# Half of the shared experts' units placed behind every third routed pair, VectorE's numbering of the second half cut in pieces, expert numbers loaded for four pairs

## The chip, the cores and the metric

One NeuronCore of a Trainium2 chip runs the whole program as a single launch. The metric is the device time of one execution in microseconds (us). Before the change it is 1398.61 us, the median of 3 runs (1395.99 to 1402.76). TensorE (PE) multiplies, VectorE (DVE) and ScalarE (ACT) do elementwise work and reductions, GpSimd (POOL) issues the indirect DMAs here, and SyncE (SP) issues the plain ones. Every engine has its own instruction queue, worked off in order; the engines meet only through semaphores.

## The reference, cut to what matters

The program computes two transformer layers on an input of 4 x 1024 tokens with 128 channels; each of the four sublayers is followed by a residual and a layer norm. The change touches only the second sublayer, a mixture of 14 routed and 2 shared experts, of which every token gets both shared experts and its two best routed ones:

```python
gates = jax.nn.softmax(xf @ router_w, axis=-1)
top_v, top_i = jax.lax.top_k(gates, TOP_K)
masked = jnp.zeros_like(gates).at[jnp.arange(N)[:, None], top_i].set(top_v)
masked = masked / (masked.sum(axis=-1, keepdims=True) + EPS)
routed = jax.vmap(lambda rw_, W1_, W2_: _ffn(xf, rw_, W1_, W2_))(rms_w, w1, w2)
routed_out = jnp.einsum('end,ne->nd', routed, masked)
shared = jax.vmap(lambda rw_, W1_, W2_: _ffn(xf, rw_, W1_, W2_))(rms_w_s, w1_s, w2_s).sum(0)
return (routed_out + shared).reshape(B, T, D)
```

`_ffn` is an RMS norm, a matmul from 128 to 256 channels, a silu, and a matmul from 256 back to 128.

## The kernel before

The 4096 tokens are 32 tiles of 128, in 8 chunks of 4 tiles and in two halves (groups) of 16 tiles. The stage `stage_experts` works in units, numbered u.

**Dense units** 0 to 15 are the two shared experts (8 chunks each). **Routed units** 16 to 61 are 46 pairs n (23 for each half): a pair is two tiles of 128 slots, and each tile belongs to one expert, which only the data decide. A unit goes through five steps on three engines:

- PE `up_dense` or `up_rows`: 6 matmuls of 512 columns, or 12 of 128 columns, into one of two buffers `up_ps`.
- ACT `silu` (L1168, L1175), then `keep_high` (L1184, L1189), which keeps an f16 high part.
- DVE `keep_low` (L1257, L1265), which keeps the f16 low part.
- PE `down_dense` (24 matmuls) or `down_rows` (12) into one of two buffers `down_ps`.
- DVE `add_dense` (L1279) adds a dense result to the activations; ACT `keep_sums` (L1197) copies a routed one out, and SP stores it to DRAM.

In its iteration u PE does the step up for unit u + 2 and then the step down for unit u. Before a pair can go up, its rows must be there: POOL scatters every token's row twice to DRAM, in expert order (`send_rows`, L974, 32 indirect DMAs per half); SP loads them in order (`load_rows`, L933, first when all 32 of a half have landed); PE transposes them (`turn_rows`, L1051, for pair u + 3 in iteration u); DVE copies them out of PSUM (`keep_rows`, L1289). A pair's two expert numbers are read by PE's sequencer from SBUF into registers and checked against their bounds (`load_experts`, L1060). Each matmul of a routed unit then has an address worked out from such a register.

Which slot a token gets needs a chain on DVE for each half: the two picks (`take_two`, L607 to L617), counts by expert (PE's `rank`), slots (`number_slots`, L748 to L761), the experts of the tiles (`number_experts`, L768 to L772) and their scales (`scale_tiles`, L776 to L781). DVE also makes the low parts of the 16 experts' weights (`lower_weights`, L1313 and L1316, from high parts that ACT makes in `halve_weights`), and `set_gates` (L792 to L802) after ACT's `exponents` (L1223 to L1225). In the kernel before all of it stands between the dense units, and the pairs start only when `rank` of both halves, both halves' slots and `set_gates` are done. PE's first routed step up also waits for all 16 experts' weights.

When all pairs of a half are stored, POOL fetches their sums back per token (`fetch_sums`, L985, a ring of 8 buffers), and DVE adds them (`join`, L1300): those of the first half two at a time behind the pairs of the second, those of the second half after the last pair. Then comes the norm, and the next stage begins.

Of the kernel before, what the change touches and what calls it, by code (L numbers as in the profile page):

```python
# [19 lines left out]
ALU = mybir.AluOpType  # L20
# [580 lines left out]
def take_two(dve, chain, r, d, part, shifted, second_ready, both_ready):  # L601
# [3 lines left out]
    first_pick, second_pick = d.pick[:, 0, at, :], d.pick[:, 1, at, :]  # L605
# [6 lines left out]
    dve.tensor_reduce(r.second[:, at], left, AX.X, ALU.max).then_inc(second_ready, 1)  # L612
    dve.wait_ge(second_ready, part + 1)
# [94 lines left out]
UNITS_ALL = DENSE + GROUPS * PAIRS_IN  # L708
ROW_RING, FETCH_RING = 4, 8
# [6 lines left out]
class Dispatch:  # L716


    def __init__(self, s):
# [14 lines left out]
        self.passed = s.sb("passed", [P, SLOT_TILES, ROUTED])  # L734
        self.weighed = s.sb("weighed", [P, SLOT_TILES, ROUTED])
# [6 lines left out]
def number_slots(dve, chain, d, rank_ps, g, slot_ready):  # L742


    ranks = rank_ps[:, 0:GROUP * ROUTED].rearrange("p (t e) -> p t e", e=ROUTED)
# [8 lines left out]
    chain(dve.tensor_tensor(d.begin[:, :], source[:, at], d.count[:, at], ALU.subtract))  # L754
    chain(dve.scalar_tensor_tensor(out=d.place[:, :, :], in0=d.begin[:, :].unsqueeze(1).to_broadcast([P, GROUP, ROUTED]),
# [6 lines left out]
    return source[:, at]  # L762


def number_experts(dve, chain, d, g, ends, expert_ready):
# [39 lines left out]
def stage_experts(nc, a, act, moe, w_all):  # L805
# [6 lines left out]
    with ExitStack() as ctx:  # L812
# [60 lines left out]
        rank_done = s.sem("rank_done")  # L873
        slot_ready = s.sem("slot_ready")
# [25 lines left out]

        ORDER = list(range(ROUTED, EXPERTS)) + list(range(ROUTED))
        FETCHES = PICKS * GROUP
        RANK_AFTER = 4

        def routed_unit(u):
            return divmod(u - DENSE, PAIRS_IN)
# [97 lines left out]
        def _(pe):  # L1004
            def up_dense(u):
                i, c = divmod(u, CHUNKS)
                e = ORDER[i]
                pe.wait_ge(w_ready, i + 1)
                if u < CHUNKS:
                    pe.wait_ge(lo_kept, c + 1)  # L1010
# [13 lines left out]
            def down_dense(u):  # L1024
                e = ORDER[u // CHUNKS]
# [3 lines left out]
                wait_count(pe, added, u - 1)  # L1029
# [12 lines left out]
            def turn_rows(u):  # L1042
                n = u - DENSE
                if n == 0:
                    pe.wait_ge(slot_ready, GROUPS)
# [10 lines left out]
            def load_experts(u):  # L1056
                g, i = routed_unit(u)
                if i == 0:
                    pe.wait_ge(expert_ready, g + 1)
                _, experts_of[u] = nc.values_load_multi_w_load_instructions(  # L1060
                    d.expert_row[0:1, g, 2 * i:2 * i + 2], [pe.engine], min_val=0, max_val=ROUTED - 1)

            def weights_of(e, part, k):
                at = W_PART * part + k * P
                return w_half[:, bass.ds(e, 1), at:at + P].squeeze(1)

            def up_rows(u):
                n = u - DENSE
                if n == 0:
                    pe.wait_ge(w_ready, EXPERTS)  # L1070
                load_experts(u)
                pe.wait_ge(rows_kept, n + 1)
                pe.wait_ge(silu_ready, u - 1)
                for j in range(2):
                    e = experts_of[u][j]
# [7 lines left out]
            def down_rows(u):  # L1083
                n = u - DENSE
                pe.wait_ge(lo_ready, u + 1)
                if n < 2:
                    pe.wait_ge(added, u - 1)
                else:
                    pe.wait_ge(sums_kept, n - 1)
                for j in range(2):  # L1090
                    e = experts_of[u][j]
# [52 lines left out]
            for u in range(DENSE):  # L1144
                if u + 2 < DENSE:
# [4 lines left out]
            for u in range(DENSE, DENSE + 3):  # L1150
                turn_rows(u)
            for u in range(DENSE, DENSE + 2):
                up_rows(u)
            for u in range(DENSE, UNITS_ALL):
                if u + 3 < UNITS_ALL:
                    turn_rows(u + 3)
                if u + 2 < UNITS_ALL:
                    up_rows(u + 2)
                down_rows(u)

        @block.scalar
        def _(sc):
            def silu(u):
                sc.wait_ge(up_done, u + 1)
                wait_count(sc, lo_ready, u - 3)
                if u < DENSE:
                    e = ORDER[u // CHUNKS]
# [3 lines left out]
                g, i = routed_unit(u)  # L1171
# [7 lines left out]
            def keep_high(u):  # L1179
                sc.wait_ge(silu_ready, u + 1)  # L1180
                wait_count(sc, down_done, u - 3)
                if u < DENSE:
                    e = ORDER[u // CHUNKS]
# [3 lines left out]
                g, i = routed_unit(u)  # L1187
# [5 lines left out]
            def keep_sums(u):  # L1193
                n = u - DENSE
# [38 lines left out]
            for u in range(DENSE):  # L1233
                silu(u)
                keep_high(u)
                if done + u < EXPERTS:
                    halve_weights(done + u)
            for part in range(PARTS):
                exponents(part)
            for u in range(DENSE, UNITS_ALL):  # L1240
                silu(u)
                keep_high(u)
                if u >= DENSE + 2:
                    keep_sums(u - 2)
# [5 lines left out]
        def _(dve):  # L1250
            chain = Chain(dve, dve_step)

            def keep_low(u):
                dve.wait_ge(hi_ready, u + 1)
                if u < DENSE:
                    e = ORDER[u // CHUNKS]
# [6 lines left out]
                g, i = routed_unit(u)  # L1263
# [8 lines left out]
            def add_dense(u):  # L1272
                i, c = divmod(u, CHUNKS)
                e = ORDER[i]
                wait_count(dve, added, u + 1 - CHUNKS)
# [8 lines left out]
            def keep_rows(u):  # L1284
                n = u - DENSE
# [1322 lines left out]
```

## Time and profile before

| what | value |
|---|---|
| median of 3 runs | 1398.61 us |
| the profiled execution, its own time | 1401.57 us |
| its span in the profile | 1399.8 us |
| busy PE, DVE, ACT, POOL | 1097.3, 1065.2, 836.1, 323.6 us |
| granted PE clock, mean | 0.874 of full speed |

The page divides the span in 40 slices of 35 us each and gives the busy tenths of each engine. The expert stage is slices 4 to 13 (about 108 to 450 us):

```profile
PE   6855775767720876999999999999999989756885
DVE  3888896333455348999989899898989989475997
ACT  2315655555521322888878788788878878433544
POOL 3955687004344231000000000000000000012430
PEclk9975787999965875999999999999999999576997
```

A digit of 7 is a busy share of 70 to 80 per cent. The line PEclk is the clock that TensorE was granted, in tenths of full speed. Times in the rows further down are us from the start of the span.

### The profile page before, as it was taken

To read this page: it belongs to the slowest core of one execution; us is meant where nothing else is said; L and a number is where in the kernel's file an instruction comes from. 1 tells how busy PE (TensorE), PEld (TensorE's weight loads), DVE (VectorE), ACT (ScalarE), POOL (GpSimd) and SP (SyncE) were. 2 spreads that over 40 slices of the span, in tenths; PEclk is the share of its full clock that TensorE was granted. 3 is DMA by queue.
4 is the path that set the end of the run, shared out by engine and by line. 5 is a ranking of instruction groups with operands and counts; after the bars stand their busy time and mean duration, and the time that the engine had idled before them with its cause. 6 is when DMAs were issued, how large, how long until landed. Compare 5 with 4: busy or idle time off the path is not lost. (4 is left out here: it accounts for less than half of the span.)

```text
span 1399.8 us, 24123 instructions
## 1 busy us (share of the span) xinstructions
PE 1097.3 (78%) x7186; PEld 456.7 (33%) x7186; DVE 1065.2 (76%) x1468; ACT 836.1 (60%) x1645; POOL 323.6 (23%) x330
## 2 busy tenths in 40 slices
PE   6855775767720876999999999999999989756885
PEld 1335454555510531222222222222222212143664
DVE  3888896333455348999989899898989989475997
ACT  2315655555521322888878788788878878433544
POOL 3955687004344231000000000000000000012430
PEclk9975787999965875999999999999999999576997
DMA  8400021224311241011101001011000140010002
GB/s 287 141 0 17 36 70 60 75 67 113 95 48 37 73 136 28 20 28 30 27 23 30 24 25 30 23 26 29 28 23 27 30 111 5 9 31 0 1 1 60
DMA packets 79405, 67.31 MB, mean 48 GB/s; under 512 B 11696, under 2 KB 66000, under 8 KB 79312
## 3 DMA queue, kind: packets, MB, share of 16 engines
q1 hardware_dynamic: 75216, 57.81, 14.3%
q0 software_dynamic: 4096, 8.40, 1.9%
q8 instruction: 41, 0.67, 0.2%
q14 instruction: 52, 0.43, 0.1%
HBM read 37.07 MB, written 28.84 MB: 47 GB/s over the span
## 5 line engine op out<-in xcount | busy, mean ns | idle before, releaser
L2019 DVE TENSOR_REDUCE at_peak<-at_score_ps 128x2 f32<-128x1024 f32 x512 | 603.8, 1221 | 57.3 <-PE at_score_ps L1869 52.7
L1960 ACT ACTIVATE at_weights<-at_key_ps 128x512 f32<-128x512 f32 x1024 | 533.0, 602 | 122.9 <-PE at_key_ps L1892 112.2
L1892 PE MATMUL at_key_ps<-queries,keys 50*128 50x512 bf16 x1024 | 319.3, 396 | 34.0 <-ACT at_weights L1960 26.3
L1905 PE MATMUL at_out_ps<-at_weights,at_values 128*32 128x512 f32 x2048 | 287.0, 634 | 0.7 <-ACT at_weights L1960 0.7
L1869 PE MATMUL at_score_ps<-keys,queries 48*128 48x512 bf16 x1024 | 265.9, 402 | 20.3 <-DVE at_peak L2019 14.4
L1892 PEld LDWEIGHTS at_key_ps<-queries,keys 50*128 50x128 bf16 x1024 | 78.0, 95 | 383.1 <-ACT at_weights L1960 347.2
L1265 DVE SCALAR_TENSOR_TENSOR ex_hidden_lo<-ex_hidden,ex_tile_scale,ex_hidden_hi 128x256 f16<-128x256 f32 x92 | 40.5, 481 | 102.8 <-ACT ex_hidden_hi L1189 102.8
L1835 POOL TENSOR_TENSOR at_level<-at_top,at_unit 128x16 bf16<-128x16 f32 x32 | 7.1, 223 | 392.6 <-DVE at_top L2010 392.6
L985 POOL DMA_INDIRECT ex_fetched<-expert_sums,ex_slot_row x64 | 61.9, 967 | 133.5 <-DMA expert_sums<-ex_sums 98.6
L1869 PEld LDWEIGHTS at_score_ps<-keys,queries 48*128 48x128 bf16 x1024 | 57.4, 95 | 100.5 <-DVE at_peak L2019 84.8
L1175 ACT ACTIVATE ex_hidden<-ex_up_ps,ex_tile_scale 128x256 f32<-128x256 f32 x92 | 38.6, 471 | 81.8 <-PE ex_up_ps L1080 78.6
L974 POOL DMA_INDIRECT expert_rows<-ex_h_pack,ex_slot_row x64 | 78.6, 1228 | 24.1 <-issue 19.2
L1078 PE MATMUL ex_up_ps<-ex_rows_ch,ex_w_half 128*128 128x128 f16 x184 | 43.6, 237 | 46.7 <-issue 44.7
L1826 POOL COPY at_values<-vals 128x128 f32 (+1 forms) x32 | 9.3, 292 | 234.6 <-PE at_out_ps L1905 234.6
L1905 PEld LDWEIGHTS at_out_ps<-at_weights,at_values 128*32 128x32 f32 x2048 | 41.0, 110 | 62.9 <-issue 56.0
L1573 PE MATMUL hd_qk_ps<-hd_lora_b,hd_lora_a 16*128 16x128 f32 x4 | 1.2, 456 | 61.0 <-DMA hd_w_k<-l_w_k 61.0
L203 PE MATMUL ra_qkv_ps<-ra_x_ch,ra_w_qkv 128*128 128x512 f32 x48 | 34.3, 804 | 13.1 <-ACT ra_q L278 4.6
L1080 PE MATMUL ex_up_ps<-ex_rows_ch,ex_w_half 128*128 128x128 f16 x184 | 43.7, 238 | 0.0
L1096 PE MATMUL ex_down_ps<-ex_w_half,ex_hidden_hi 128*128 x184 | 43.3, 236 | 0.3 <-DVE ex_hidden_lo L1265 0.2
L1097 PE MATMUL ex_down_ps<-ex_w_half,ex_hidden_hi 128*128 x184 | 43.4, 236 | 0.1
L1189 ACT ACTIVATE ex_hidden_hi<-ex_hidden,ex_tile_scale 128x256 f16<-128x256 f32 x92 | 41.7, 500 | 1.5
L1079 PE MATMUL ex_up_ps<-ex_rows_ch,ex_w_half 128*128 128x128 f16 x184 | 42.4, 231 | 0.0
(323 smaller groups left out, 1705.0 us busy)
## 6 DMA issues: line engine op xcount, KB each, us to landing
keys<-k_terms SPq DMA_DIRECT2D x192, 32.0 KB
queries<-q_terms SPq DMA_DIRECT2D x192, 32.0 KB
expert_rows<-moe_blank SPq DMA_DIRECT2D x2, 2944.0 KB, 16.4
expert_sums<-ex_sums SPq DMA_DIRECT2D x46, 128.0 KB, 1.9
ex_rows<-expert_rows SPq DMA_DIRECT2D x22, 256.0 KB, 3.1
heads_out<-at_out_sb SPq DMA_DIRECT2D x128, 32.0 KB, 1.6
q_terms<-hd_terms SPq DMA_DIRECT2D x8, 384.0 KB, 2.9
k_terms<-hd_terms SPq DMA_DIRECT2D x8, 384.0 KB, 3.4
```

The lines of the kernel that those rows point to most:

```text
L974: pool.indirect_dma_start(rows_dram[g], at_slots(g, k, t), h_pack[:, GROUP * g + t, :, :].rearrange("p h c -> p (h c)"), None).then_inc(ro ...
L985: pool.indirect_dma_start(fetched[:, n % FETCH_RING, :], None, sums_dram[g], at_slots(g, k, t)).then_inc(fetch_in[n % FETCH_RING // 2], 16)
L1078: pe.matmul(out, weights_of(e, 0, k), rows_ch[:, n % 3, j, 0, :], start=True, stop=False)
L1079: pe.matmul(out, weights_of(e, 0, k), rows_ch[:, n % 3, j, 1, :], start=False, stop=False)
L1080: mm = pe.matmul(out, weights_of(e, 1, k), rows_ch[:, n % 3, j, 0, :], start=False, stop=True)
L1096: pe.matmul(out, hidden_hi[:, u % 4, k, cols], weights_of(e, 2, k), start=first, stop=False)
L1097: pe.matmul(out, hidden_hi[:, u % 4, k, cols], weights_of(e, 3, k), start=False, stop=False)
L1869: mm = pe.matmul(score_ps[half][:, hh, :], queries[at:at + STACK, slot, qt * P:(qt + 1) * P], keys[at:at + STACK, slot, half * CHUNK:(half ...
L1892: pe.matmul(key_ps[at % BANKS][:, :], keys[lines, slot, kt * P:(kt + 1) * P], queries[lines, slot, half * CHUNK:(half + 1) * CHUNK], start ...
L1905: mm = pe.matmul(out_ps[at:at + VCOLS, :], values[:, slot % 2, kt, hh, :], weights[:, kt % 2, hh, half * CHUNK:(half + 1) * CHUNK], start= ...
L1960: sc.activation(weights[:, kt % 2, hh, half * CHUNK:(half + 1) * CHUNK], key_ps[at % BANKS][:, :], ACT.Exp).then_inc(tile_used, 1)
L2019: dve.tensor_reduce(peak[:, slot, half, :, qt:qt + 1], score_ps[half][:, :, :], AX.X, ALU.max).then_inc(peak_done, 1)
```

## The change

All 62 units now stand in one list, `plan`. Units 0 to 7 are the first shared expert. After them come the 46 pairs, and behind each third pair (n = 2, 5, ..., 23) one unit of the second shared expert. All engines walk this list; PE's iteration u still does `turn_rows` of unit u + 3, up of u + 2, down of u. DVE's iteration u now begins with `keep_rows(u + 3)`, ahead of `keep_low(u + 1)`.

`take_two` is split in `take_first` and `take_second`, the scan over expert counts (`begin_experts`) is split from `number_slots`, and the scales from the experts' numbers; DVE does one piece per unit. The second half's ranks are first copied from PSUM to SBUF (`keep_ranks`), because the rows of the pairs use that PSUM. Two experts' weights are made per unit instead of one. `exponents` stands behind unit 20, `set_gates` behind units 22 and 25. The expert numbers are stored premultiplied by 1024, PE loads those of four pairs at once, and the check against the bounds is left out. PE waits only for the first half's slots before the first pair.

```diff
+FIRST_DENSE = 8
+BATCH = 4
...
-    dve.tensor_copy(d.expert_row[:, g, :], d.expert[:, :]).then_inc(expert_ready, 1)
+    dve.tensor_scalar(d.expert_row[:, g, :], d.expert[:, :], float(4 * W_PART), None, ALU.mult).then_inc(expert_ready, 1)
...
-        RANK_AFTER = 4
+        RANK_AFTER = 3
+        EXPONENTS_AT = 20
+        JOIN_FROM = 4
+
+        plan = [(i, None) for i in range(FIRST_DENSE)]
+        rest = FIRST_DENSE
+        for n in range(GROUPS * PAIRS_IN):
+            plan.append((None, n))
+            if n % 3 == 2 and rest < DENSE:
+                plan.append((rest, None))
+                rest += 1
...
                 if n == 0:
-                    pe.wait_ge(slot_ready, GROUPS)
+                    pe.wait_ge(slot_ready, 1)
+                    pe.wait_ge(rank_kept, 1)
...
-                _, experts_of[u] = nc.values_load_multi_w_load_instructions(
-                    d.expert_row[0:1, g, 2 * i:2 * i + 2], [pe.engine], min_val=0, max_val=ROUTED - 1)
+                pairs = min(BATCH, PAIRS_IN - i)
+                _, loaded = nc.values_load_multi_w_load_instructions(
+                    d.expert_row[0:1, g, 2 * i:2 * (i + pairs)], [pe.engine], min_val=0, max_val=(ROUTED - 1) * 4 * W_PART,
+                    skip_runtime_bounds_check_because="the experts' numbers are cut to the last expert where they are made")
+                for k in range(pairs):
+                    experts_of[n + k] = loaded[2 * k:2 * k + 2]
...
+            for u in range(UNITS_ALL):
+                if is_pair(u + 3):
+                    turn_rows(u + 3)
+                if is_pair(u + 2):
+                    up_rows(u + 2)
+                elif u + 2 < UNITS_ALL:
                     up_dense(u + 2)
-                down_dense(u)
+                if is_pair(u):
+                    down_rows(u)
+                else:
+                    down_dense(u)
                 if u == RANK_AFTER:
                     rank(1)
...
+                for i in range(done, min(done + 2, EXPERTS)):
+                    halve_weights(i)
+                done += 2
+                if u == EXPONENTS_AT:
+                    for part in range(PARTS):
+                        exponents(part)
+                if u >= 2 and is_pair(u - 2):
                     keep_sums(u - 2)
...
+            keep_low(0)
             lowered = 2
-            for u in range(DENSE):
-                keep_low(u)
...
+            for u in range(UNITS_ALL):
+                if is_pair(u + 3):
+                    keep_rows(u + 3)
                 if u + 1 < UNITS_ALL:
                     keep_low(u + 1)
-                if u + 3 < UNITS_ALL:
-                    keep_rows(u + 3)
-                i = u - DENSE - PAIRS_IN - JOIN_FROM
+                if u > 0 and not is_pair(u - 1):
+                    add_dense(u - 1)
+                for i in range(lowered, min(lowered + 2, EXPERTS)):
+                    lower_weights(i)
+                lowered += 2
+                if u == 0:
+                    choose_first(1)
+                if u == 2:
+                    choose_second(1)
+                if u == 4:
+                    keep_ranks()
+                    number_tiles(0)
+                if u == 5:
+                    scale_of_tiles(0)
+                if u == 9:
+                    ends = begin_experts(dve, chain, d, d.ranks)
+                if u == 11:
+                    number_slots(dve, chain, d, d.ranks, 1, slot_ready)
+                if u == 14:
+                    number_tiles(1)
+                if u == 17:
+                    scale_of_tiles(1)
...
+                i = plan[u][1] - PAIRS_IN - JOIN_FROM if is_pair(u) else -1
                 if 0 <= i < FETCHES // 2:
                     join(2 * i)
                     join(2 * i + 1)
```

## Rows read from the trace of the kernel before

**Rows 1.** Busy time by stretch: stretch, us, then engines, granted clock, DMA share, GB/s.

```profile
220.00:229.00 9.00, 0.58 (x4) 0.35 (x4) 7.34 (x25) 0.00 (x0) 6.87 (x8) 0.60 0.13 51
229.00:239.00 10.00, 7.70 (x68) 6.64 (x68) 3.31 (x8) 5.51 (x13) 7.87 (x8) 0.51 0.17 61
260.00:300.00 40.00, 28.38 (x311) 21.03 (x311) 13.43 (x35) 22.16 (x55) 0.00 (x0) 1.00 0.24 67
```

**Rows 2.** Waits between 230 and 400 us: who waited for whom, total, times, longest.

```profile
PE ex_up_ps L1078 <- issue: 44.7, 44, 1.2
```

**Rows 3.** Line L1060, PE's sequencer: count, duration ns min/median/max, first and last start.

```profile
L1060 PEldq FUSED_REGOPS  x92: 151/151/172, 228.4 to 390.2; - x92
L1060 PEldq SEQ_ASSERT  x92: 18/18/28, 228.7 to 390.4; - x92
L1060 PEldq TENSOR_LOAD <-ex_expert_row x46: 532/536/833, 227.5 to 389.3; - x46
```

**Rows 4.** Timeline of TensorE: the first pair's end, then one pair at full clock.

```profile
236.71 0.47 PEld L1051 LDWEIGHTS ex_rank_ps<-ex_ident,ex_rows 128*128 128x128 f16 x4
...
303.24 0.10 PEld L1078 LDWEIGHTS ex_up_ps<-ex_rows_ch,ex_w_half 128*128 x1 [1.18 <-issue]
...
305.53 0.24 PEld L1051 LDWEIGHTS ex_rank_ps<-ex_ident,ex_rows 128*128 128x128 f16 x4
```

**Rows 5.** Tile ex_down_ps: the last matmul of the routed steps down.

```profile
L1098 PE MATMUL ex_down_ps<-ex_w_half,ex_hidden_lo x184: 219/219/314, 235.7 to 395.9; 128*128 x184
```

**Rows 6.** Timeline of VectorE among the dense units.

```profile
155.31 0.82 DVE L768 TENSOR_TENSOR ex_passed<-ex_tile_index,ex_sum_b 128x644 f32<-128x644 f32 x1
...
157.35 0.82 DVE L776 TENSOR_TENSOR ex_passed<-ex_expert,moe_index 128x644 f32<-128x644 f32 x1
...
161.65 1.28 DVE L1257 SCALAR_TENSOR_TENSOR ex_hidden_lo<-ex_hidden,moe_scales,ex_hidden_hi 128x1024 f16<-128x1024 f32 x1
162.85 1.12 DVE L1279 SCALAR_TENSOR_TENSOR act<-ex_down_ps,moe_down_inverse,act 128x128 f32<-128x128 f32 x4
...
164.68 1.28 DVE L1257 SCALAR_TENSOR_TENSOR ex_hidden_lo<-ex_hidden,moe_scales,ex_hidden_hi 128x1024 f16<-128x1024 f32 x1
...
182.07 0.17 DVE L748 TENSOR_SCALAR ex_count<-ex_rank_ps 128x14 f32<-128x14 f32 x1
...
185.55 1.28 DVE L1257 SCALAR_TENSOR_TENSOR ex_hidden_lo<-ex_hidden,moe_scales,ex_hidden_hi 128x1024 f16<-128x1024 f32 x1
```

**Rows 7.** Timeline of ScalarE: dense units, then the exponents between two table loads.

```profile
207.40 1.11 ACT L1168 ACTIVATE ex_hidden<-ex_up_ps,moe_scales 128x1024 f32<-128x1024 f32 x1 [0.44 <-PE ex_up_ps L1021]
...
212.67 1.12 ACT L1168 ACTIVATE ex_hidden<-ex_up_ps,moe_scales 128x1024 f32<-128x1024 f32 x1 [0.34 <-PE ex_up_ps L1021]
...
214.99 1.28 ACT L1223 ACT_TABLE_LOAD   x1
...
217.18 1.28 ACT L1175 ACT_TABLE_LOAD   x1
```

**Rows 8.** The page's groups: busy, mean ns of one, then idle time before them.

```profile
L1265 DVE SCALAR_TENSOR_TENSOR ex_hidden_lo<-ex_hidden,ex_tile_scale,ex_hidden_hi 128x256 f16<-128x256 f32 x92 | 40.5, 481 | 102.8 <-ACT ex_hidden_hi L1189 102.8
...
L1175 ACT ACTIVATE ex_hidden<-ex_up_ps,ex_tile_scale 128x256 f32<-128x256 f32 x92 | 38.6, 471 | 81.8 <-PE ex_up_ps L1080 78.6
...
L1189 ACT ACTIVATE ex_hidden_hi<-ex_hidden,ex_tile_scale 128x256 f16<-128x256 f32 x92 | 41.7, 500 | 1.5
```

**Rows 9.** POOL's sends (first, 22nd, 32nd), then SP's first loads of rows.

```profile
146.57 1.21 POOL L974 DMA_INDIRECT expert_rows<-ex_h_pack,ex_slot_row  x1 [4.87 <-DVE ex_slot_row L761]
...
177.57 2.72 POOL L974 DMA_INDIRECT expert_rows<-ex_h_pack,ex_slot_row  x1 [0.30 <-issue]
...
194.82 1.39 POOL L974 DMA_INDIRECT expert_rows<-ex_h_pack,ex_slot_row  x1 [0.30 <-issue]
...
197.49 2.03 SPq L933 DMA_DIRECT2D ex_rows<-expert_rows  x4
```

**Rows 10.** DMA issues of the page: KB each, median us from issue to landing.

```profile
ex_rows<-expert_rows SPq DMA_DIRECT2D x22, 256.0 KB, 3.1
```

More of the change, by code:

```diff
@@ L598, in find_first, with take_first @@
     return rank, over_experts(r.first[:, :])
-def take_two(dve, chain, r, d, part, shifted, second_ready, both_ready):
+def take_first(dve, chain, r, d, part, shifted, second_ready):
     at = slice(PART * part, PART * (part + 1))
     hit, left = r.hit[:, :, :], r.left[:, :, :]
-    first_pick, second_pick = d.pick[:, 0, at, :], d.pick[:, 1, at, :]
+    first_pick = d.pick[:, 0, at, :]
     dve.wait_ge(shifted, part + 1)
@@ L612, in take_two, with take_second @@
     dve.tensor_reduce(r.second[:, at], left, AX.X, ALU.max).then_inc(second_ready, 1)
+def take_second(dve, chain, r, d, part, second_ready, both_ready):
+    at = slice(PART * part, PART * (part + 1))
+    hit, left = r.hit[:, :, :], r.left[:, :, :]
+    first_pick, second_pick = d.pick[:, 0, at, :], d.pick[:, 1, at, :]
     dve.wait_ge(second_ready, part + 1)
@@ L1232, in _ @@
             done = CHUNKS - 3
-            for u in range(DENSE):
+            for u in range(UNITS_ALL):
                 silu(u)
                 keep_high(u)
[L1236 to L1243, printed above, removed]
+                for i in range(done, min(done + 2, EXPERTS)):
[4 more added lines that the diff above has]
+                        exponents(part)
+                if u >= 2 and is_pair(u - 2):
                     keep_sums(u - 2)
@@ L1376, in shift_part, with choose_first, choose_second, keep_ranks @@
                 shift_logits(dve, chain, choice, moe.rms, logit_ps, part, shifted)
-            def choose(part):
+            def choose_first(part):
+                take_first(dve, chain, choice, d, part, shifted, second_ready)
+            def choose_second(part):
                 if part > 0:
                     dve.wait_ge(rank_done, part)
-                take_two(dve, chain, choice, d, part, shifted, second_ready, both_ready)
-            def place(g):
-                dve.wait_ge(rank_done, g + 1)
-                return number_slots(dve, chain, d, rank_ps[g], g, slot_ready)
-            def number_tiles(g, ends):
+                take_second(dve, chain, choice, d, part, second_ready, both_ready)
+            def keep_ranks():
+                dve.wait_ge(rank_done, GROUPS)
+                dve.tensor_copy(d.ranks[:, :], rank_ps[1][:, 0:(GROUP + 1) * ROUTED]).then_inc(rank_kept, 1)
+                dve.wait_ge(rank_kept, 1)
+            def number_tiles(g):
                 number_experts(dve, chain, d, g, ends, expert_ready)
+            def scale_of_tiles(g):
                 scale_tiles(dve, chain, d, g, moe.index, moe.scales, tile_scaled)
@@ L1404, in _ @@
             scale_tokens(6)
-            choose(0)
+            choose_first(0)
+            choose_second(0)
             scale_tokens(7)
@@ L1409, in _ @@
             lower_weights(1)
-            ends = place(0)
+            dve.wait_ge(rank_done, 1)
+            ends = begin_experts(dve, chain, d, rank_ps[0])
+            number_slots(dve, chain, d, rank_ps[0], 0, slot_ready)
             shift_part(1)
+            keep_low(0)
             lowered = 2
-            for u in range(DENSE):
-                keep_low(u)
-                if u > 0:
-                    add_dense(u - 1)
-                if lowered < EXPERTS:
-                    lower_weights(lowered)
-                    lowered += 1
-                if u == 1:
-                    number_tiles(0, ends)
-                if u == 3:
-                    choose(1)
-                if u == 6:
-                    ends = place(1)
-                if u == 8:
-                    number_tiles(1, ends)
```

106 lines of the change are left out of this document (50 added, 56 removed).

## The prediction

> **What bounds the kernel now.** The page comes first: in its line of 40 slices PE stands at 9 through the attention behind it, while in the expert stage (slices 4 to 13) no engine stays near full, so something there waits. The busy time by stretch cuts it up. From 260 to 300 us, in the middle of the pairs, PE is busy 28.4 of 40 us, ACT 22.2, DVE 13.4, at full clock: nobody is full. Between the last dense unit and the first pair PE does 0.58 us in 9 us [rows 1]. The view of waits says what PE lacks within the pairs: 44.7 us, in 44 pieces of about 1.02 us, it waits ahead of the first matmul of a step up, and not for another engine but for issue [rows 2]. The view of the line that loads the expert numbers fills that gap: per pair one TENSOR_LOAD of two values (536 ns), two FUSED_REGOPS (151 ns each) and two SEQ_ASSERT (18 ns each), 874 ns on PE's own sequencer, in its order [rows 3]. So the pairs are bound by PE's sequencer, and ACT and DVE wait for it (78.6 us at the silus, 102.8 us at the low parts) [rows 8]. The last step down ends at 395.9 us [rows 5]. POOL can fetch the second half's sums only then, and the norm waits for these, so a shift of this moment is a shift of the end. My sum is the shift of that one moment.
>
> **The first pair.** PE stops in iteration 5 at `turn_rows(8)`: it needs the first half's rows, which SP loads when 32 sends have landed. Before, these ran from 146.57 to 196.2 us, and SP started at 197.49, 1.3 us after the last [rows 9]. Their pace is POOL's: 1.26 us at least (0.96 and a gap of 0.30), 1.55 in the mean, single ones 2.7 while DVE works. So the rows land at DRAM between 146.6 + 32 x 1.26 + 1.3 = 188.2 us and 197.5. DVE is idle for part of the time in the changed kernel (it blocks too, below), so from about the 22nd send, at 177.57 us [rows 9], I take the short pace: 10 more, 193.5 us. A load takes 3.1 us to land [rows 10], the four transposes at half clock 0.47 [rows 4], the copy 0.4: **197.8 us**.
>
> DVE stands still as well, because `keep_rows(8)` is the first thing in its iteration 5. Behind it queue, all after 197.8: low part of unit 6 (1.2), the add and two experts' weights (1.83 with one expert, so 2.6 with two), the scales of the first half's tiles (161.65 - 157.35 = 4.3), `keep_rows(9)` 0.4, low part 1.2, add and the last two experts 2.6 [rows 6]. That is 12.3 us, and PE's first `up_rows` waits for the last of them, all 16 experts' weights: 210.1 us. Then PE does up 8 (1.26), down 6, up 9, down 7, up 10, down 8. A pair's up and down take 305.53 - 303.24 = 2.29 together at full clock, 12 matmuls each [rows 4], so I take 1.15 for one and 2.3 for a dense down's 24, twice what these need later, since PE comes from rest and the first 10 us of pairs before had a granted clock of 0.51 [rows 1]; two sets of transposes take 0.4 each. 3 x 1.15 + 1.15 + 2 x 2.3 + 0.8 = 10.0: the first pair's step down ends at **220.1 us**. Before, it ended at 236.7 [rows 4]. First term: **-16.6 us**. Bounds: 188.2 for the landing gives -22; 197.5, with two of DVE's steps waiting for PE (2.3 each), gives -8.
>
> **The dense units moved.** At that moment 8 dense units are still to come that were done before. PE is the engine they cost: their matmuls need no register, and at the end of the dense stretch, where nothing but PE set the pace, a unit took (212.67 - 207.40) / 2 = 2.63 us [rows 7]. **+21.0 us.** Bounds: nothing hides in PE's order, so no more than the 3.0 us that DVE's own work per dense unit takes (1.2 + 1.83) [rows 6], +24; less if the sequencer runs ahead under the long matmuls and so covers a load behind each, down to 8 x (2.63 - 1.02) = +13.
>
> **The loads.** The 43 gaps still ahead of that moment go: 43 x 1.02 = **-43.9 us** [rows 2]. In their place stand 11 loads of eight values (one in four pairs; a half has 23 pairs, so six per half, the first already done). The trace has only loads of two. If the load is one access, eight cost 0.54 us, if it is one access per value, 4 x 0.536 = 2.14 [rows 3]. One row can't part a fixed from a per-value share; I take the middle, 1.34, with 0.05 for dispatch: 11 x 1.39 = **+15.3 us** (6.5 to 24.1). Every address still needs a sum in a register (the register plus a constant), so premultiplying gets no term.
>
> The Trainium skill has two sentences on this. "DMA: Bandwidth & Descriptors" (section on latency and other measured facts) gives a `tensor_load` a floor of about 600 ns, to be spread by unrolling four times; the 536 ns of [rows 3] lies near it, and by that rule the term would be some 7 us. "Runtime: NRT & Kernel Launch" (section on instruction fetch) says about 200 ns per register even in bulk, for loads from HBM; by that, eight values are 1.6 us, an estimate, and the term 18 us, and the rule speaks against batching. No run here shows which holds.
>
> **DVE's and ACT's pieces among the pairs.** Begin and slots 3.48, numbers 2.04, scales 4.3 [rows 6], the exponents with two table loads 3.47 on ACT [rows 7], gates about 3.05 twice (7.34 less three row copies of 0.4) [rows 1]. Before, they stood where PE waited or was idle. A step down comes two iterations, some 5.3 us, behind its step up, and the chain between is 2 x (0.471 + 0.500 + 0.481) = 2.9 [rows 8]: 2.4 us of slack. Cut in two, begin and slots (3.48) fit; what sticks out is 1.9 + 1.1 + 0.65 + 0.65 = 4.3, a little more where a dense unit's longer chain is near: **+5 us** (0 to 19.4, their whole sum).
>
> **Queues.** POOL's second half of sends no longer follows the first but DVE's unit 11, at about 229 us; at 1.55 each it lands at 280. SP asks for it just before `store_sums(17 + 1)`, 22 iterations after 220.1. A pair's period was (389.3 - 227.5) / 45 = 3.60 [rows 3], and 2.6 without the gap: 17 x 2.6 + 5 x 2.63 + 4 x 1.39 + 4 = 67, so 287. Nothing waits. A fetch by POOL takes 1.26, two per pair 2.5, no more than the pair's 2.6 to 2.9; the tail behind the last pair is unchanged.
>
> **Sum**: -16.6 + 21.0 - 43.9 + 15.3 + 5 = **-19.2 us**. The profiled execution took 1401.57, so it would take 1382.4; it lies 3 us above the median of the runs, 1398.61, from which I forecast **1379 us**. The interleaving alone is a loss of 9; the loads pay for it.
>
> **Rivals.**
> - Values are read one by one: the load of eight costs 2.14, only checks and dispatch are saved. -19.2 + 8.8 = -10.4: 1388 us. For it: 536 ns for two is long for one access. Against: no row. The Trainium skill's page "Runtime: NRT & Kernel Launch" leans this way.
> - One access for all: -19.2 - 8.8 = -28.0, 1371 us; a cover behind dense units would look the same. The floor in the Trainium skill's page "DMA: Bandwidth & Descriptors" leans this way.
> - Every moved piece is paid in full, because DVE's wait for rows at the head of its iteration couples it to PE: 19.4 in place of 5, 1394 us. Against: the waits of ACT and DVE on PE in the pairs [rows 8].
> - The second half's rows come late and the kernel is slower. Place: SP's wait in front of `store_sums(18)`, with PE's `turn_rows` of pair 23 behind it; two pairs of slack, so it costs from 292 us on. If all 32 sends took the longest time shown, 2.72 + 0.30 [rows 9], they would land at 229 + 96.6 + 1.3 = 327, a loss of 35, 16 net: 1414 us. It decides from 311 us, 2.5 us per send. For it: it now starts 33 us later. Against: the mean of 1.55, and that DVE is busy less.
>
> **How the numbers follow.** Within 0.5% (7 us) a measurement of this kernel can't tell a change from none, so faster means under 1391.6 us. Forecast 0.42, one by one 0.18, one access 0.22, pieces in full 0.10, late rows 0.08. Faster takes the first and third and, since its own spread crosses that bound, 0.10 of the second: 0.74. Same: 0.08 + 0.09 = 0.17. Slower: 0.09. The range is 1367 to 1394: below, one access with rows landing early; above, values one by one with half the pieces' price, and late rows with a part of the stalls are left out.
>
> **What would show it.** The load's line with 12 TENSOR_LOADs of eight, and its mean (0.54 or 2.14) decides between the first two rivals; no FUSED_REGOPS on it. PE and DVE idle until about 197 us, DVE full from there to 210, PE's first pair down ending near 220. One dense unit of some 2.6 us per three pairs. The pairs at 2.6 us without a load. The last step down near 377 us. SP's rows of the second half asked for after their landing. The prediction is wrong if PE still idles about 1 us per pair, if the last step down is later than 392, or if the time from there to the end has changed.

## The result, and the profile after

The changed kernel took 1362.03 us (median of 4 runs, 1359.98 to 1369.32), the kernel before, on the same chip, 1399.49 (4 runs): a ratio of 0.974 (95% interval 0.970 to 0.979). The forecast was 1379, with a range of 1367 to 1394: the direction was right, the gain was 37 us and not 19, and the time lies below the range. The profiled execution took 1359.98, its span is 1358.1.

Busy time by stretch in the kernel after (stretch, us, then engines, granted clock, DMA share, GB/s), which answers to [rows 1]:

```profile
180.00:200.00 20.00, 1.90 (x8) 1.00 (x9) 1.27 (x2) 0.00 (x0) 10.53 (x12) 0.50 0.30 90
200.00:211.00 11.00, 2.79 (x31) 1.86 (x29) 10.83 (x24) 2.27 (x2) 0.00 (x0) 0.81 0.02 6
211.00:221.00 10.00, 8.50 (x103) 8.45 (x104) 3.59 (x12) 4.20 (x10) 0.00 (x0) 0.64 0.01 2
250.00:300.00 50.00, 44.80 (x540) 35.49 (x537) 34.42 (x87) 39.87 (x84) 17.32 (x18) 0.93 0.34 96
```

TensorE and VectorE stand still until 200 us, then VectorE alone is full for 11 us, then TensorE. Among the pairs (last line) TensorE is busy 90% of the time where it was 71%. The timeline of SP's queue, TensorE and VectorE shows who started whom (start, duration, then idle time and its releaser); [rows 4, 6, 9] are the rows of before:

```profile
195.20 2.03 SPq L963 DMA_DIRECT2D ex_rows<-expert_rows  x4
...
198.10 0.59 PE L1089 MATMUL ex_rank_ps<-ex_ident,ex_rows 128*128 128x128 f16 x4 [26.47 <-DMA ex_rows<-expert_rows]
...
198.73 0.42 DVE L1325 COPY ex_rows_ch<-ex_rank_ps 128x512 f16<-128x512 f16 x1 [20.87 <-PE ex_rank_ps L1089]
...
202.88 0.83 DVE L792 TENSOR_TENSOR ex_passed<-ex_expert,moe_index 128x644 f32<-128x644 f32 x1
...
210.94 0.48 DVE L1352 SCALAR_TENSOR_TENSOR ex_w_half<-moe_w,moe_w_scale,ex_w_half 128x256 f16<-128x256 f32 x1
...
220.95 0.10 PEld L1089 LDWEIGHTS ex_rank_ps<-ex_ident,ex_rows 128*128 128x128 f16 x1
```

This is the forecast's first step nearly line by line: rows turned at 198 us, VectorE's queue of twelve microseconds behind them, the last lowered weights at 211.4, the first pair's step down followed by the next transposes at 220.95 (forecast 220.1).

The waits of TensorE between 215 and 400 us (who waited for whom, total, times, longest), against [rows 2], and the load's line, against [rows 3]:

```profile
PE ex_up_ps L1120 <- issue: 9.5, 5, 2.4
PE ex_up_ps L1120 <- DVE ex_rows_ch L1325: 6.7, 6, 2.0
PE ex_down_ps L1135 <- DVE act L1315: 1.5, 1, 1.5
```

```profile
L1099 PEldq TENSOR_LOAD <-ex_expert_row x12: 628/1297/2528, 211.5 to 351.4; - x12
```

The wait for issue fell from 44.7 us in 44 pieces to 9.5 in 5. There are 12 loads and no check. One by one they fall into two groups: the first half's six took 0.63 to 0.93 us, the second half's 1.67 to 2.53. (Five loads of a half bring eight numbers, the sixth brings the last six.)

The step-down line over the run of pairs (duration ns min/median/max, first and last start) is the yardstick of all that follows, since it doesn't depend on what the attention does later. [rows 5] had 395.9; in full:

```profile
L1098 PE MATMUL ex_down_ps<-ex_w_half,ex_hidden_lo x184: 219/219/314, 235.7 to 395.9; 128*128 x184
```

```profile
L1137 PE MATMUL ex_down_ps<-ex_w_half,ex_hidden_lo x184: 219/219/314, 220.2 to 363.4; 128*128 x184
```

The last start (the prediction calls it the end) moved by 32.5 us (forecast 19.2). I call last less first start the **row**: 160.2 us before, 143.2 after. The remaining 9 us of the profiled gain lie behind it, in a part of the program that the change doesn't touch; they are taken up in the last experiment.

### The profile page after: what moved, and what is told of

The parts are those of the page before. It is cut to its first block and busy times, and to the rows that moved or that the text cites. A ratio compares the mean times of both kernels' runs of the same rounds, so it can differ in the third digit from the quotient of the medians.

```text
span 1358.1 us, 23903 instructions
## 1 busy us (share of the span) xinstructions
PE 1066.9 (79%) x7186; PEld 453.4 (33%) x7186; DVE 1065.9 (78%) x1469; ACT 834.8 (61%) x1645; POOL 315.6 (23%) x330
## 5 line engine op out<-in xcount | busy, mean ns | idle before, releaser
L1941 PE MATMUL at_key_ps<-queries,keys 50*128 50x512 bf16 x1024 | 315.9, 391 | 36.3 <-ACT at_weights L2009 28.2
L1954 PE MATMUL at_out_ps<-at_weights,at_values 128*32 128x512 f32 x2048 | 280.3, 620 | 0.7 <-ACT at_weights L2009 0.7
L1004 POOL DMA_INDIRECT expert_rows<-ex_h_pack,ex_slot_row x64 | 71.1, 1111 | 59.9 <-DVE ex_slot_row L777 41.0
L1325 DVE COPY ex_rows_ch<-ex_rank_ps 128x512 f16<-128x512 f16 x46 | 19.4, 422 | 54.9 <-PE ex_rank_ps L1089 54.5
L1120 PE MATMUL ex_up_ps<-ex_rows_ch,ex_w_half 128*128 128x128 f16 x184 | 41.8, 241 | 26.0 <-issue 19.2
L1135 PE MATMUL ex_down_ps<-ex_w_half,ex_hidden_hi 128*128 x184 | 41.8, 240 | 2.8 <-DVE act L1315 1.5
L1204 ACT ACTIVATE ex_hidden<-ex_up_ps,moe_scales 128x1024 f32<-128x1024 f32 x16 | 17.7, 1108 | 39.8 <-PE ex_up_ps L1058 39.8
L1136 PE MATMUL ex_down_ps<-ex_w_half,ex_hidden_hi 128*128 x184 | 42.0, 240 | 0.0
```

The costliest lines, as they stand in the source:

```text
L1004: pool.indirect_dma_start(rows_dram[g], at_slots(g, k, t), h_pack[:, GROUP * g + t, :, :].rearrange("p h c -> p (h c)"), None).then_inc(ro ...
L1120: pe.matmul(out, weights_of(e, 0, k), rows_ch[:, n % 3, j, 0, :], start=True, stop=False)
L1135: pe.matmul(out, hidden_hi[:, u % 4, k, cols], weights_of(e, 2, k), start=first, stop=False)
L1136: pe.matmul(out, hidden_hi[:, u % 4, k, cols], weights_of(e, 3, k), start=False, stop=False)
L1941: pe.matmul(key_ps[at % BANKS][:, :], keys[lines, slot, kt * P:(kt + 1) * P], queries[lines, slot, half * CHUNK:(half + 1) * CHUNK], start ...
L1954: mm = pe.matmul(out_ps[at:at + VCOLS, :], values[:, slot % 2, kt, hh, :], weights[:, kt % 2, hh, half * CHUNK:(half + 1) * CHUNK], start= ...
```

## The experiments

Two theories after the result: **P**, a pair is cheaper than I priced it (its sequencer's block is longer than TensorE's idle time), and dense units among the pairs cost their full time; **L**, a dense unit lends TensorE's sequencer a lead that hides the loads. For the two kinds of load: **A**, loads of eight are slow where they cross a multiple of 32 bytes; **T**, other traffic makes them slow. "Stretch" in the expectations runs from the end of the first pair's step down, so it is about 1 us shorter than the row.

In the table, each ratio is against runs of the kernel before that were made beside that kernel's own (their medians are 1396.0 to 1399.5). The two "once more" are one run each. The span behind the last is the profile's span less the last start of the row. In e6 and e8 every pair uses the first pair's two experts: these two kernels leave the other experts out and serve only to measure.

| kernel | median us | ratio [95%] | row: first, last, length | span behind last |
|---|---|---|---|---|
| before / once more | 1399.49 / 1394.97 | 1 | 235.7, 395.9, 160.2 / 233.1, 393.2, 160.1 | 1003.9 / 999.7 |
| after / once more | 1362.03 / 1363.69 | 0.974 [0.970, 0.979] | 220.2, 363.4, 143.2 / 220.6, 363.4, 142.8 | 994.7 / 998.4 |
| e1 loads only | 1364.13 | 0.979 [0.976, 0.982] | 232.5, 356.8, 124.3 | 996.9 |
| e2 all but the loads | 1396.74 | 0.999 [0.997, 1.001] | 220.5, 390.4, 169.9 | 1006.8 |
| e3 16 dense first | 1340.03 | 0.961 [0.959, 0.963] | 218.6, 343.9, 125.3 | 993.3 |
| e4 table of 48 columns | 1356.01 | 0.973 [0.970, 0.977] | 219.3, 352.3, 133.0 | 997.5 |
| e5 check off, loads of two | 1369.27 | 0.982 [0.979, 0.985] | 233.6, 367.8, 134.2 | 993.3 |
| e6 one load for the run | 1330.77 | 0.953 [0.950, 0.956] | 231.0, 328.7, 97.7 | 999.7 |
| e7 16 first, 48 columns | 1335.26 | 0.955 [0.951, 0.959] | 218.7, 336.1, 117.4 | 997.6 |
| e8 after, one load | 1340.37 | 0.961 [0.956, 0.967] | 220.3, 340.8, 120.5 | 996.9 |
| e9 pieces only | 1380.83 | 0.988 [0.983, 0.993] | 218.9, 379.5, 160.6 | 998.2 |
| e10 loads of eight, checked | 1386.61 | 0.993 [0.989, 0.996] | 233.2, 383.4, 150.2 | 996.5 |

**e1: the loads alone**, in the kernel before.

```diff
-    d.expert_row[0:1, g, 2 * i:2 * i + 2], [pe.engine], min_val=0, max_val=ROUTED - 1)
+    d.expert_row[0:1, g, 2 * i:2 * (i + pairs)], [pe.engine], ..., skip_runtime_bounds_check_because=...)
```

The numbers are stored premultiplied and the addresses made from them here too, as in the changed kernel.

> The kernel before with the loads alone changed: eight values for four pairs, no check, premultiplied numbers; the 16 dense units stay ahead of all pairs. Theory L (a dense unit among the pairs lends PE's sequencer a lead: while the array works off 30 matmuls with fixed addresses the sequencer runs ahead, and that hides the load and shortens the pairs behind it): here no dense unit stands among the pairs, so every load is seen by PE. 46 gaps of 1.02 us go, six loads of about 0.8 us (first half) and six of about 2.1 us (second half) come: -46.9 + 17.4 = -29 us, about 1370. Theory P (each pair became cheaper by itself, about 2.45 us without a load in place of 2.58, and the dense units have nothing to do with it): 46 x 0.13 = 6 us more, -35, about 1364.

1364.13 us; row 124.3, 35.9 less than before. The loads alone bring about as much as the whole change. That is theory P's number.

**e2: everything but the loads** (numbers loaded two at a time and checked, old addresses).

```diff
-BATCH = 4
+BATCH = 1
```

> The changed kernel with the loads of before: two values per pair, checked, not premultiplied; order and pieces stay. Theory L: the dense units' lead hides the gap of about two pairs behind each, some 16 of 43 gaps; against the changed kernel +27 x 1.02 less the 9.5 us of loads that PE sees there = +18, about 1380. Theory P: every gap is seen, +43.9 - 9.5 = +34, about 1396, near the kernel before.

1396.74 us, no change in the medians. The first step down comes 15.2 us earlier than before, and the row grew by 9.7 us. So the last step down comes 5.5 us earlier, which the medians don't show; the part behind it, 1006.8 us, is the longest of all profiles. Some 21 us of dense work were put into the row, so part of that work does hide gaps (L has a share). TensorE's waits ahead of a step up show it: among the dense units (pairs 3 to 26) 15 of 24 pairs wait at most 0.43 us, behind them one of 19 does. Pairs 5 to 7:

```profile
231.07 0.23 PE L1120 MATMUL ex_up_ps<-ex_rows_ch,ex_w_half 128*128 128x128 f16 x1 [0.30 <-issue]
...
236.10 0.23 PE L1120 MATMUL ex_up_ps<-ex_rows_ch,ex_w_half 128*128 128x128 f16 x1 [0.26 <-ACT ex_hidden L1204]
...
240.10 0.28 PE L1120 MATMUL ex_up_ps<-ex_rows_ch,ex_w_half 128*128 128x128 f16 x1 [1.31 <-issue]
```

**e3: the changed kernel with all dense units first.**

```diff
-FIRST_DENSE = 8
+FIRST_DENSE = 16
```

> The changed kernel with all 16 dense units ahead of the pairs (plan without interleaving), all else as changed. The 8 dense units now run while PE and DVE waited for the first half's rows (173 to 198 us). Theory P (a dense unit among the pairs costs its full 2.63 us): 8 x 2.63 = -21 us against the changed kernel, about 1341, if the first pair's step down still ends near 221 us. Theory L (it costs about 1.2 us net, because its lead hides loads and shortens pairs): -10 us, about 1352; the loads of the first half, 5 x 0.85 us, are then seen as PE's idle time ahead of a step up.

1340.03 us, 22 us faster than the changed kernel: moving the units was a loss. The first pair's step down even starts 1.6 us earlier, and the units fill time in which TensorE waited for rows: from 180 to 200 us it is busy 15.5 us, where it was 1.9 in the changed kernel. Row 125.3 against 143.2: 17.9 us for eight units.

**e4: the table two columns wider**, so that the second half's numbers begin at byte 192 of a row and not at 184.

```diff
-        self.expert_row = s.sb("expert_row", [P, GROUPS, SLOT_TILES], I32)
+        self.expert_row = s.sb("expert_row", [P, GROUPS, SLOT_TILES + 2], I32)
```

> The changed kernel with 48 in place of 46 columns for a half's expert numbers in SBUF, so that the second half's loads too start on a multiple of 32 bytes. Theory A (a load of eight that crosses a multiple of 32 bytes takes about 2.1 us, one that does not 0.8): the six loads of the second half fall from 1.67 to 2.53 us to 0.6 to 0.9, -6 x 1.3 = -8 us, about 1354. Theory T (they are slow because of the transfers of sums and fetches that run then): no change in the loads, 1362.

The load's line and the step-down line of e4:

```profile
L1099 PEldq TENSOR_LOAD <-ex_expert_row x12: 588/626/923, 210.8 to 341.6; - x12
```

```profile
L1137 PE MATMUL ex_down_ps<-ex_w_half,ex_hidden_lo x184: 219/219/219, 219.3 to 352.3; 128*128 x184
```

The slow group is gone (longest 0.92 against 2.53 us), the last step down comes 11 us earlier: theory A. That a crossing of 32 bytes is at work, and not the start at 24 over a multiple as such, is my reading; the run changed both. The loads of two in the kernel before speak for it: the 11 that start 24 bytes over a multiple, and cross none, took 536 to 540 ns, no more than the others. A load of eight from another place in the row was not run.

**e5: only the check taken out** of the kernel before; loads of two stay.

```diff
-    d.expert_row[0:1, g, 2 * i:2 * i + 2], [pe.engine], min_val=0, max_val=ROUTED - 1)
+    d.expert_row[0:1, g, 2 * i:2 * i + 2], [pe.engine], ..., skip_runtime_bounds_check_because=...)
```

Premultiplied numbers come with it, as in e1. They leave the count of address sums as it was, 16 a pair, and e10 against e1, which differ in the check alone, is the control.

> The kernel before with loads of two and no bounds check (the numbers premultiplied, the flat view of the weights); nothing else. What the check alone is worth. From the end of the first pair's step down to the last step down the kernel before takes 159 us. Theory R (the check is worth what its rows show, two FUSED_REGOPS of 151 ns and two SEQ_ASSERT of 18 ns, 0.34 us a pair): 43 x 0.34 = 15 us less, 144 to 145 us, the kernel some 1382. Rival B (the check is all of the block that is not the load, 1.17 less 0.54): 27 us less, 132 us, 1369. Rival N (the load alone blocks, the check goes beside it): 159 us, 1396.

1369.27 us, row 134.2: the check alone is 26.0 us, rival B. Its instructions' durations (two of 151 and two of 18 ns a pair [rows 3]) make 14.5 of that. The period of a pair shows it directly; TensorE's transposes come once a pair, here in the kernel before and then in e5, at full clock:

```profile
301.85 0.38 PE L1051 MATMUL ex_rank_ps<-ex_ident,ex_rows 128*128 128x128 f16 x4
...
305.56 0.38 PE L1051 MATMUL ex_rank_ps<-ex_ident,ex_rows 128*128 128x128 f16 x4
...
309.23 0.38 PE L1051 MATMUL ex_rank_ps<-ex_ident,ex_rows 128*128 128x128 f16 x4
...
312.79 0.38 PE L1051 MATMUL ex_rank_ps<-ex_ident,ex_rows 128*128 128x128 f16 x4
```

```profile
301.31 0.38 PE L1052 MATMUL ex_rank_ps<-ex_ident,ex_rows 128*128 128x128 f16 x4
...
304.39 0.38 PE L1052 MATMUL ex_rank_ps<-ex_ident,ex_rows 128*128 128x128 f16 x4
...
307.41 0.38 PE L1052 MATMUL ex_rank_ps<-ex_ident,ex_rows 128*128 128x128 f16 x4
...
310.49 0.38 PE L1052 MATMUL ex_rank_ps<-ex_ident,ex_rows 128*128 128x128 f16 x4
```

(312.79 - 301.85) / 3 = 3.65 us a pair with the check, (310.49 - 301.31) / 3 = 3.06 without: 0.59 x 43 pairs = 25 of the 26.0.

**e6: one load for the whole run** in the kernel before, without check.

```diff
+                if u == DENSE:
+                    _, experts_of[u] = nc.values_load_multi_w_load_instructions(d.expert_row[0:1, 0, 0:2], ...)
+                experts_of[u] = experts_of[DENSE]
```

> The kernel before with one load of two values for the whole run, without check: every pair takes the first pair's two experts, so the output is not the reference's, but each matmul keeps its register address. What all loads and checks together cost. Theory I (a gap is TensorE's idle time, 1.02 us): 43 x 1.02 = 44 us off 159, 115 us. Theory S (a gap is the sequencer's whole block, 1.17 us or more, of which TensorE's idle time shows only a part): 109 us or less, down to 44 pairs at 2.3 us, 101. With loads of four pairs the stretch was 123.

Row 97.7, under both theories. The address line shows why: the addresses' sums too are made only once now, 4 of this form where the kernel before has 184 (and so on three more lines), so the run took out more than the loads. And what is left is no longer paced by the sequencer alone: TensorE's wait ahead of a step up is now for VectorE's copy of the rows, 15.4 us.

```profile
L1081 PEldq FUSED_REGOPS  x4: 42/44/46, 226.3 to 227.1; - x4
L1081 PE MATMUL ex_up_ps<-ex_rows_ch,ex_w_half 128*128 128x128 f16 x184 | 35.4, 228 | 15.5 <-DVE ex_rows_ch L1292 15.4
```

So it doesn't tell I from S: what it undercuts may be the loads' or the sums'. The periods under e7 do.

**e7: all dense units first, and the wider table**: e3 and e4 together.

> The changed kernel with all 16 dense units ahead of the pairs and the 48-column table, in which no load of eight crosses a multiple of 32 bytes. Theory A (the crossing is the second half's price also here; alignment brought the last step down 11 us forward with the units interleaved): stretch 113 to 119 us in place of 124, last step down 333 to 338, 1330 to 1335 us. Rival T (dense units ahead already cover the longer loads, or the gain was TensorE's clock): 124 us, 1340.

1335.26 us, row 117.4, last step down 336.1: A's numbers. This is the best version that keeps all of the computation, 27 us below the changed kernel. The granted clock over the row was 1.00, and 0.93 in e3, but the rival that the gain was the clock's does not hold: one by one the second half's six loads add up to 11.75 us in e3 and to 3.89 in e7, and the row is shorter by just this difference, 7.9 us. The load's line in e3 and in e7:

```profile
L1099 PEldq TENSOR_LOAD <-ex_expert_row x12: 589/1148/2226, 209.7 to 332.6; - x12
```

```profile
L1099 PEldq TENSOR_LOAD <-ex_expert_row x12: 587/601/832, 209.7 to 325.4; - x12
```

e7's transposes at full clock, then those of e3 around a slow load (granted clock 0.82 in that stretch):

```profile
247.66 0.38 PE L1089 MATMUL ex_rank_ps<-ex_ident,ex_rows 128*128 128x128 f16 x4
...
250.03 0.38 PE L1089 MATMUL ex_rank_ps<-ex_ident,ex_rows 128*128 128x128 f16 x4
...
252.44 0.38 PE L1089 MATMUL ex_rank_ps<-ex_ident,ex_rows 128*128 128x128 f16 x4
...
254.98 0.38 PE L1089 MATMUL ex_rank_ps<-ex_ident,ex_rows 128*128 128x128 f16 x4
...
258.07 0.38 PE L1089 MATMUL ex_rank_ps<-ex_ident,ex_rows 128*128 128x128 f16 x4
```

```profile
270.96 0.38 PE L1089 MATMUL ex_rank_ps<-ex_ident,ex_rows 128*128 128x128 f16 x4
...
273.45 0.38 PE L1089 MATMUL ex_rank_ps<-ex_ident,ex_rows 128*128 128x128 f16 x4
...
278.16 0.63 PE L1089 MATMUL ex_rank_ps<-ex_ident,ex_rows 128*128 128x128 f16 x4
...
280.24 0.39 PE L1089 MATMUL ex_rank_ps<-ex_ident,ex_rows 128*128 128x128 f16 x4
```

A pair without a load takes (254.98 - 247.66) / 3 = 2.44 us, the fourth, with an aligned load of eight, 3.09: 0.65 more. In e3 a load that crosses makes 4.71, and the next pair is 0.36 shorter: 1.9 net. And 3.65 - 2.44 = **1.21 us** is what a checked load of two cost the kernel before.

**e8: the changed kernel with one load for the run** (as e6).

> The changed kernel with one load of two values for the whole run (every pair takes the first pair's experts, so the output is not the reference's). What 8 dense units among the pairs cost where there is no load to hide. The difference of its stretch to that of the kernel before with one load, over 8, is a unit's own price. Theory P (a unit costs its 2.6 us, or the 2.2 that loads of eight left): 18 to 21 us more. Theory L (a unit lends the sequencer a lead that hides something even without loads): 10 us or less.

Row 120.5, 22.8 more than e6. About 1 us of it is VectorE's pieces, which e6 lacks (0.4 by e9, 1.0 from e1 to e3), so a unit costs some 2.7 us: P's side. (Waits for VectorE's copies stand in both kernels, 15.4 us in e6 and 10.1 here, so this is an estimate.) With loads to hide, eight units cost 15.6 (e4 less e7) or 17.9 (after less e3), and with checked loads of two 9.3 (e2 less e9). So a dense unit does lend the sequencer a lead, but never as much as it costs.

**e9: VectorE's pieces only** (16 dense units first, loads of two, checked; what is left of the change is VectorE's and ScalarE's new order and TensorE's wait for the first half's slots alone).

```diff
-FIRST_DENSE = 8
-BATCH = 4
+FIRST_DENSE = 16
+BATCH = 1
```

> The changed kernel with all 16 dense units ahead of the pairs and the loads as before (two values, checked): VectorE's pieces alone. The step-down row runs over 160.2 us in the kernel before and 169.9 in the interleaved kernel with checked loads of two. Theory P (pieces bring the first pair forward and cost about 1 us among the pairs; a dense unit among pairs costs some 1 to 3 us net): first step down near 219, row 160 to 162, last step down 379 to 381, about 1382 us. Rival L (with checked loads a dense unit hides its whole cost, so taking it out gains nothing): last step down 388 to 390, 1393.

1380.83 us, row 160.6, last step down 379.5: P. The pieces bring the first pair forward by 16.8 us and cost 0.4 among the pairs. e2 differs from this kernel in the place of the eight units alone and is 16 us slower: with the dear loads too, moving them was a loss.

**e10: loads of eight, every value checked**, in the kernel before.

> The kernel before with loads of eight values, each value checked; nothing else. Completes the square of check and load: the step-down row is 160.2 us (two values, checked), 134.2 (two, unchecked), 124.3 (eight, unchecked). Theory R (the check costs the sequencer 0.3 us a value wherever it stands, 26 us in all): 150 us, about 1386. Rival H (eight checks in a row run in the lead that three pairs without a load give, and are partly hidden): under 143, about 1378 or less.

1386.61 us, row 150.2: R, to the microsecond. Check and load add up:

| row, us | checked | unchecked |
|---|---|---|
| two values | 160.2 | 134.2 |
| eight values | 150.2 | 124.3 |

The check is worth 26.0 and 25.9, the batch 10.0 and 9.9. The wait for issue in e10 is 38.7 us in 11 pieces of up to 4.3: eight checks in a row are not hidden.

**e11, e12: the kernels before and after once more.**

> The kernel before once more, unchanged, for a second profile. From the end of the last step down to the end of the span it took 1003.9 us, the changed kernel 994.7. Theory C (that part varies from run to run with TensorE's granted clock in the attention): last step down at 396 within 1 us, the rest anywhere from 993 to 1007. Rival K (the rest is 9 us longer in this kernel for a cause in the code): 1003 to 1005.

> The changed kernel once more, unchanged, for a second profile. Theory C: last step down at 363 within 1 us, the rest anywhere from 993 to 1007. Rival K: 994 to 996.

The parts behind the last step down took 999.7 and 998.4 us where they had taken 1003.9 and 994.7: both of K's ranges are missed, and of the difference of 9.2 us 1.3 is left. The first step down of before came 2.6 us earlier this time, so its last is at 393.2, outside what I expected. Where the 4 us went shows at the attention's end. Last rows of its output's matmul in both profiles of the kernel before, and the busy time from the last score to there:

```profile
L1905 PE MATMUL at_out_ps<-at_weights,at_values x2048: 592/617/1062, 552.1 to 1218.0; 128*32 128x512 f32 x187
```

```profile
1179.00:1218.00 39.00, 33.18 (x154) 5.46 (x153) 26.28 (x16) 25.93 (x51) 0.44 (x2) 0.70 0.02 4
```

```profile
L1905 PE MATMUL at_out_ps<-at_weights,at_values x2048: 592/617/1063, 549.2 to 1210.0; 128*32 128x512 f32 x187
```

```profile
1176.00:1213.00 37.00, 28.41 (x158) 5.51 (x153) 26.52 (x16) 26.70 (x52) 0.44 (x2) 0.85 0.02 5
```

The same matmuls, 33.2 us of TensorE at a granted clock of 0.70 in the one execution, 28.4 at 0.85 in the other (and 25.1 at 1.00 and 28.5 at 0.85 in the two of the changed kernel). From the last score's peak (1180.2 and 1177.4) to 1218.0 and 1210.0 that is 37.8 and 32.6 us for one and the same program. So most of the 9.2 was the clock of single executions. In the 14 profiles this part ranges from 993.3 to 1006.8 without following the edits.

## Why the prediction was wrong, point by point

- **The mechanism was right.** The pairs were bound by TensorE's sequencer, and the gain comes with the loads. Loads alone: 1364; everything but the loads: 1397.
- **The first pair's step down** held: -15.8 us (236.71 to 220.95) for -16.6. So did the order of events that led there. It did not take the moved units: with all 16 ahead of the pairs it starts as early (e9, e3).
- **The loads are the step that failed: -28.6 forecast, -35.9 measured (e1), -35.3 in the changed order (e9 to e3).** The failing number is the gap, "43 x 1.02", taken from TensorE's idle time [rows 2]. TensorE's last transposes still run while its sequencer is already in the load (in the pair at 301.85 us the load starts at 301.87, the last transpose ends at 302.23), so the idle time comes out shorter than the block: the period shows 1.21, and 43 x 0.19 = 8 us. The sequencer's own rows would have told it before: the last load starts at 389.3 [rows 3], the next wait behind it, in the row below of the kernel before, at 390.5.

```profile
L1073 PEldq EVENT_SEMAPHORE  x46: 51/51/51, 229.0 to 390.5; - x46
```

- Of that block the check was half (0.59 us), where its instructions' durations make 0.34. What lies between the rows counts as well: by the Trainium skill's "Perfetto Trace Analysis" (section on sequencer-only instructions) fetch and decode stand ahead of the start that a profile reports, and the pushed semaphore behind its end. The trace agrees: in the kernel before, each row of this block starts 58 to 59 ns (medians) behind the end of the one ahead of it, 0.23 us for the check's four.
- **The price of a load of eight**, 1.39, was right in the mean and for no single load: five at 0.65 and six at 1.9 are 14.7 against 15.3. That the mean fits is luck. Neither rival on values read one by one or at once describes it; position in memory does. The Trainium skill's "DMA: Bandwidth & Descriptors" (section on latency and other measured facts) puts the floor of a `tensor_load` at about 600 ns. Aligned loads show about that (median 601 ns in e7; loads of two lie under it, 536), and by it the term would be some 7 us, an estimate, as soon as the table is aligned.
- **The dense units: +21.0 forecast, +17.9 measured** (after less e3). The lead that I named as a bound exists, at about 0.5 us a unit (2.7 by e8 against 17.9 / 8 = 2.2).
- **The pieces: +5 forecast, +0.4 (before to e9) to +1.0 (e1 to e3).** They fit into the slack almost whole.
- **Together**: -15.8 + 17.9 - 35.6 + 0.7 = -32.8, against -32.5 read. The forecast's -19.2 misses by 13.3: the loads' 7, the pieces' 4, the units' 3, the first pair -1. All of the larger misses had one sign, and the range was drawn as if they would cancel.
- **"The interleaving alone is a loss of 9; the loads pay for it"** was half right. Everything but the loads neither gained nor lost (e2). The moved units alone were a loss with either kind of load: leaving them out gains 16 us with checked loads of two (e2 to e9) and 22 us in the changed kernel (e3).
- **Late rows** did not happen. POOL waited 36.1 us for the second half's numbers and issued the last send at 271.5, which with the 2.3 us that the first half's last send took to land makes 273.8 (an estimate); SP's first load of these rows, the 13th of all, started at 279.9. The forecast had 280 and 287: both came 6 to 7 us earlier, in the same order.
- **Open**: the medians differ by 37.5 us, the last step down by 32.5 in one pair of profiles and 29.8 in the other. The remaining 5 to 8 us lie behind it, within what the same program varies by from run to run; whether any of it belongs to the change was not settled.

## What to carry to other kernels

Where an engine's own sequencer is the bound, price a block from its rows, from the start of the first instruction to the start of the next one that matters, or from the period of the loop; the engine's idle time and the sum of durations both come out short. Ask of each part of a bundled change what it brings by itself: here the early start came without the moved units (e9), the units cost 9 to 18 us of the row in every kernel that computes the whole, and without them the changed kernel is 22 us faster. A check per value on an engine's sequencer is not free because it is short: here it cost more than the batching of the loads gained.

## What the runs showed of the hardware

- A load of eight numbers into TensorE's registers took 0.59 to 0.93 us where it starts at a multiple of 32 bytes and 1.93 to 2.53 where it starts 24 bytes over one (all kernels with loads of eight); two columns of padding removed that (e4: 588 to 923 ns for all twelve). Loads of two, 532 to 842 ns, showed no such split. A load of six numbers from a multiple of 32 bytes took 0.82 to 0.83 us, longer than most aligned loads of eight; why is open.
- A bounds check of one loaded value cost 0.30 us of sequencer time (26 us over the 86 values of the row), where the two instructions in it last 151 and 18 ns.
- Making a pair's addresses cost at least about 0.45 us as well: with the sums made once (e6), the transposes come 1.98 us apart (285.55 to 293.48 us, four pairs, clock 1.00), against 2.44 in e7. It may be more, since in each of the four TensorE also waits 0.24 us for VectorE's copy of the rows.
